# Gathers eight tiles ahead, weights rounded by ScalarE, fetches ahead of a barrier, and small reorderings in a two-layer mixture-of-experts network

## The edit

- GpSimd issues eight gathers before its first scatter, and behind scatter `j` the gather of tile `j + 8` instead of `j + 6`. The buffers stay six.
- The rounded copies of the second layer's weights go from VectorE to ScalarE, at the same tiles.
- The fetches of the first two pairs of the first layer's results stand ahead of the barrier, the others behind it.
- `lanes` is made by 32 comparisons of 128x128 with a scalar for each partition, instead of 4 of 128x1024 with a broadcast operand; the lane numbers are float32 for it.
- In the second layer, the logits of two pairs are computed before the next two are transposed.
- Ahead of the last attention, the first pair is normalised before the moments of the second pair are taken.

```diff
-... lane_of = ... own(f"lane_of_{layer}", [P, R * TOPK], BF16)
+... lane_of = ... own(f"lane_of_{layer}", [P, R * TOPK])
@@ sync
+                for c in range(NCH if layer == 1 else 2):
+                    fetch(sp, c)
                 if layer == 1:
-                    for c in range(NCH):
-                        fetch(sp, c)
@@ gpsimd
-                for j in range(NXG):
+                for j in range(NXG + 2):
                     gather(j)
                 pool.wait_ge(z["idy"], z0["idy"] + 1)
                 for j in range(NT):
                     scatter(j)
-                    if j + NXG < NT:
-                        gather(j + NXG)
+                    if j + NXG + 2 < NT:
+                        gather(j + NXG + 2)
@@ scalar
                     if p + 2 < NT:
                         high(p + 2)
+                    if layer == 0 and 3 <= p < 3 + E:
+                        if p == 3:
+                            act.wait_ge(s_raw3, 16)
+                        act.activation(wHL3[:, p - 3, 0, :], wraw3[:, p - 3, 1, :], ACT.Copy).then_inc(s_h3, 1)
@@ tensor
-                    for c in range(NCH):
-                        pair_transposes(pe, c, c4)
-                    for c in range(NCH):
-                        pe.wait_ge(z["lt"], z0["lt"] + c + 1)
-                        for i in range(4):
-                            x = logits(...)
-                        if c % 2 == 1:
-                            x.then_inc(z["lgp"], 1)
+                    for half in ((0, 1), (2, 3)):
+                        for c in half:
+                            pair_transposes(pe, c, c4)
+                        for c in half:
+                            pe.wait_ge(z["lt"], z0["lt"] + c + 1)
+                            for i in range(4):
+                                x = logits(...)
+                        x.then_inc(z["lgp"], 1)
@@ vector
-                    for q in range(CHK):
-                        some = slice(q * RK // CHK, (q + 1) * RK // CHK)
-                        dve.tensor_tensor(lanes[:, some], lane_of[:, some, None].to_broadcast([P, RK // CHK, P]),
-                                          iotab[:][:, None].to_broadcast([P, RK // CHK, P]), ALU.is_equal).then_inc(z["one"], 1)
+                    for i in range(RK):
+                        x = dve.tensor_scalar(lanes[:, i], iotab[:], lane_of[:, i:i + 1], None, ALU.is_equal)
+                        if i % (RK // CHK) == RK // CHK - 1:
+                            x.then_inc(z["one"], 1)
@@ vector, tiles
-                    if layer == 0 and 3 <= p < 3 + E:
-                        if p == 3:
-                            dve.wait_ge(s_raw3, 16)
-                        dve.tensor_copy(wHL3[:, p - 3, 0, :], wraw3[:, p - 3, 1, :]).then_inc(s_h3, 1)
@@ last attention, sync
-            for c in range(NCH):
+            for c in range(2, NCH):
                 fetch(sp, c)
@@ last attention, vector (summed is combine and then measured: moments and variance)
             summed(0)
-            summed(1)
+            combine(dve, 0, 1)
             pair_apply(dve, 0)
+            measured(1)
             pair_low(dve, 0)
```

More of the change, by code:

```diff
@@ L1000, in experts @@
             parts = own(f"parts_{layer}", [P, 2, R * TOPK], I32)
-            tile_of, lane_of = own(f"tile_of_{layer}", [P, R * TOPK], BF16), own(f"lane_of_{layer}", [P, R * TOPK], BF16)
+            tile_of, lane_of = own(f"tile_of_{layer}", [P, R * TOPK], BF16), own(f"lane_of_{layer}", [P, R * TOPK])
             wtmp = own("wtmp", [P, P]) if layer == 0 else None
@@ L1187, in _ @@
                 else:
-                    for c in range(NCH):
-                        pair_transposes(pe, c, c4)
-                    for c in range(NCH):
-                        pe.wait_ge(z["lt"], z0["lt"] + c + 1)
-                        for i in range(4):
-                            x = logits(row(1, i % 2, 2 * c + i // 2), pair_columns(c)[:, i * P:(i + 1) * P])
-                        if c % 2 == 1:
-                            x.then_inc(z["lgp"], 1)
+                    for half in ((0, 1), (2, 3)):
[4 more added lines that the diff above has]
+                            for i in range(4):
+                                x = logits(row(1, i % 2, 2 * c + i // 2), pair_columns(c)[:, i * P:(i + 1) * P])
+                        x.then_inc(z["lgp"], 1)
                 def ranks(g):
@@ L1839, in finished, with measured @@
                 pair_variance(dve, chv, c, c4)
+            def measured(c):
+                ln_moments(dve, chv, range(S), (2 * c, 2 * c + 1))
+                pair_variance(dve, chv, c)
             def summed(c):
                 combine(dve, 0, c)
-                ln_moments(dve, chv, range(S), (2 * c, 2 * c + 1))
-                pair_variance(dve, chv, c)
+                measured(c)
             summed(0)
-            summed(1)
+            combine(dve, 0, 1)
             pair_apply(dve, 0)
+            measured(1)
             pair_low(dve, 0)
```

## The program it belongs to

```python
t = t + _L2_attn_ref(_ln_t(t), ...)
t = t + _L2_ffn_ref(_ln_t(t), ...)    # 2048 tokens, 8 experts, top 2, gelu, hidden 512
t = t + _L3_attn_ref(_ln_t(t), ...)   # 8 heads of 16, per image
t = t + _L3_ffn_ref(_ln_t(t), ...)    # 8 experts, top 2, silu(x w1) * (x w3), hidden 256
# an expert layer:
top_w, top_idx = jax.lax.top_k(softmax(x @ gate_w), 2)
out = sum over the two experts of top_w * down(act(up(x)))
```

## Where the time went without the edit

| what | us |
|---|---|
| median of 3 runs | 657.54 (657.32 to 657.60) |
| the profiled execution: its time, its span | 658.85, 657.0 |
| PE busy | 523.2 (80%) |
| DVE busy | 442.0 (67%) |
| ACT busy | 274.2 (42%) |
| POOL busy | 291.7 (44%) |
| 78 scatters on POOL (L1091): busy, idle before | 80.7, 55.7 |
| 78 gathers on POOL (L1085): busy, idle before | 75.8, 34.0 |
| 8 comparisons for `lanes` on DVE (L1372), all | 12.9 |
| 8 rounding copies of 128x768 on DVE (L1469), all | 4.6 |

### Its profile

How to read it: one execution, slowest core, us unless ns; L and a number is a source line. 1 busy time by engine, 2 the same in 40 slices (tenths; PEclk the granted TensorE clock), 3 DMA queues, 4 the chain that set the end, 5 groups by cost and what they waited for, 6 DMA issues and landing times. The chain is left out here.

```text
span 657.0 us, 10582 instructions
## 1 busy us (share of the span) xinstructions
PE 523.2 (80%) x3070; PEld 403.0 (61%) x3070; DVE 442.0 (67%) x1266; ACT 274.2 (42%) x714; POOL 291.7 (44%) x272
## 2 busy tenths in 40 slices
PE   9997967996589898999247999999856778777752
PEld 5784555976537787887135877777636445555531
DVE  2737579989783566443178799999996854445435
ACT  4613253102204444444114899999942023333321
POOL 1192457976434677665112111111111257777740
PEclk9797596998579999999655555555555798998995
DMA  5000060000901111111230000000004011111116
GB/s 214 1 0 1 13 243 0 1 2 9 311 8 34 45 45 43 48 45 37 63 82 0 1 2 0 0 0 0 1 2 128 1 36 49 49 52 45 51 37 189
DMA packets 26508, 31.07 MB, mean 47 GB/s; under 512 B 3105, under 2 KB 21538, under 8 KB 26338
## 3 DMA queue, kind: packets, MB, share of 16 engines
q1 hardware_dynamic: 21474, 20.29, 9.6%
q0 software_dynamic: 4992, 10.23, 6.0%
HBM read 20.16 MB, written 10.36 MB: 46 GB/s over the span
## 5 line engine op out<-in xcount | busy, mean ns | idle before, releaser
L1091 POOL DMA_INDIRECT rows_out<-yo,idy x78 | 80.7, 1035 | 55.7 <-DVE yo L1453 45.7
L1085 POOL DMA_INDIRECT xg<-rows_in,idx x78 | 75.8, 972 | 34.0 <-issue 21.9
L1445 DVE TENSOR_TENSOR hidden<-ps,hidden 128x512 fp32r<-128x512 f32 (+1 forms) x78 | 43.3, 555 | 51.9 <-ACT hidden L1154 51.9
L1147 ACT ACTIVATE hraw<-ps 128x512 f32<-128x512 f32 (+1 forms) x78 | 38.3, 491 | 83.9 <-PE ps L1249 83.9
L1270 PE MATMUL ps<-wHL,hidden 128*128 x234 | 69.8, 350 | 1.5 <-DVE yo L1453 0.4
L1140 ACT ACTIVATE xa<-ps 128x128 fp32r<-128x128 f32 x78 | 21.6, 278 | 87.9 <-PE ps L1235 87.8
L1273 PE MATMUL ps<-wHL,hidden 128*128 x234 | 54.4, 232 | 0.0
L1605 ACT ACTIVATE p<-s 128x256 bf16<-128x256 bf16 x128 | 51.6, 414 | 3.4 <-DVE s L1797 2.9
L1270 PEld LDWEIGHTS ps<-wHL,hidden 128*128 128x128 f32 x234 | 44.7, 191 | 9.8 <-issue 9.3
L1247 PE MATMUL ps<-wHL,xa 128*128 x78 | 35.1, 450 | 16.6 <-issue 13.4
L1440 DVE TENSOR_TENSOR hraw<-hraw,ps 128x256 f32<-128x256 f32 x39 | 16.4, 421 | 45.3 <-ACT hraw L1147 45.3
(11 more groups left out here) (286 smaller groups left out, 1398.4 us busy)
## 6 DMA issues: line engine op xcount, KB each, us to landing
wraw<-in_ex SPq DMA_DIRECT2D x2, 2048.0 KB, 10.0
rows_in<-both SPq DMA_DIRECT2D x8, 512.0 KB, 6.2
both<-rows_out SPq DMA_DIRECT2D x16, 256.0 KB, 5.1
wraw<-in_ex SPq DMA_DIRECT2D x1, 3072.0 KB, 12.5
w<-in_pack SPq DMA_DIRECT2D x1, 1582.0 KB, 8.4
xg<-rows_in,idx POOLq DMA_INDIRECT x78, 2.6
rows_out<-yo,idy POOLq DMA_INDIRECT x78, 2.3
xs<-in_x SPq DMA_DIRECT2D x4, 256.0 KB, 4.7
```

Source lines behind the costliest of these rows:

```text
L1085: pool.indirect_dma_start(xg[:, j % NXG, :], None, xs_d[:], bass.IndirectOffsetOnAxis(idx[:, j:j + 1], 0)).then_inc(ld[j % NXG], 16)
L1091: pool.indirect_dma_start(ys_d[:], bass.IndirectOffsetOnAxis(idy[:, j:j + 1], 0), yo[:, j % NYO, :], None).then_inc(st[j % NYO], 16)
L1147: act.activation(hraw[:, j % 2, :], ps[:, HB + j % 2, 0:hid], ACT.Gelu if layer == 0 else ACT.Silu).then_inc(z["act"], 1)
L1445: dve.tensor_tensor(hL[:, j % 2, :], ps[:, HTB + j % 2, 0:hid], hH[:, j % 2, :].bitcast(F32), ALU.subtract).then_inc(z["hL"], 1)
```

## A guess before measuring

GpSimd's two issues a tile were taken to bound the second expert layer, TensorE's work the first. Terms 8 + 3 + 2 + 0.5 + 3 + 1.8 = 18.3 us, taken as 17, gave 640.5 us, range 634 to 648.

## Timing with the edit

The kernel now needs 3.5% less time.

The changed kernel takes 634.11 us (633.09 to 638.01, four runs), the kernel before beside it 657.57 us: a ratio of 0.9652, with a 95% interval of 0.9608 to 0.9696, or 23 us less. The profiled execution took 635.12 us and its span is 633.3 us.

A forecast was written before the change was run, and what follows sets the result against it.

The forecast's parts named there:

- The second layer gains 8 us: Second expert layer: GpSimd's issues run back to back at 2.56 us a tile with gathers eight ahead; 8 us counted of 9.
- the last scatter stays 12.2 us behind the last gather: Second expert layer's tail: last gather would go at 615.1 us, last scatter 12.2 us later at 627.3 instead of 636.75.
- The first layer gains 3 us of the 10 that TensorE's gaps could give: First expert layer: TensorE's own work bounds it; of 10 us of gaps over the stage, 3 us were counted.
- The ceiling of 10 us: First expert layer: TensorE busy 27.2 of 30 us, so at most 2.8 us per 30 can go, 10 us over the stage.
- ScalarE has room for the copies: First expert layer: VectorE loses eight copies that ScalarE has room for; no separate size given.
- Small comparisons save 2 us in the first layer and at most 0.5 in the second: Lane comparisons ahead of the first gather: 32 small ones take some 4.2 us instead of 6.70; second layer at most 0.5.
- The estimate of 0.13 us for one: Lane comparisons: a small one takes about 0.13 us, estimated from 0.87 us for four of twice the width in the attention.
- The bound of 0.5 us in the second layer: Second layer's lane comparisons: GpSimd's row product ends at 521.9 us, so they save 0.5 us at most.
- The fetches ahead of the barrier save 3 us: After the first expert layer: two fetches ahead of the barrier are there when the block opens, saving 3 us.
- Normalising first saves 1.4 us, the split logits 0.4 us: Heads after the first expert layer: normalising pair 0 before pair 1's moments gives 1.4 us, the split logits 0.4 us.
- the forecast of 17 us: Whole kernel: total gain taken as 17 us from terms summing to 18.3, as not every term adds up fully.
- The strongest way to the other side: Small comparisons cost 0.28 us each, copies delay first-layer activations 1 us each, deeper gathers give nothing: 662 us; slower 0.03.

## Review

### Why the time fell by 23 us, and what the forecast had wrong

**The main cause** is that the gathers go out eight tiles ahead of the scatters instead of six. With that alone the kernel took 637.38 us, 0.9691 of the kernel before, 20 of the 23 us; without it, and with all else of the change, it took 653.88 us, 0.9937. It acted on both expert layers: from first to last scatter the first went from 109.3 to 97.0 us and the second from 99.7 to 90.6 us.

How it works can be followed in the chain of waits of the kernel before. These lines are one turn of it in the second layer (start us, us, what; L1453 is a tile's result, L1091 its scatter, L1235 the transpose of a gathered tile and L1247 an up product):

```profile
535.90 0.34 DVE yo L1453
...
537.02 1.00 POOL rows_out L1091
538.02 0.30 issue
538.33 2.53 DMA xg<-rows_in,idx
...
540.90 0.33 PE ps L1235
541.23 0.52 issue
541.75 0.49 PE ps L1247
...
544.06 0.43 DVE yo L1453
```

A result lets its scatter go, the gather follows the scatter in GpSimd's list, its transfer takes 2.5 to 3.5 us, TensorE transposes it, and only then can it go on to the tiles ahead of it. The turn takes 8.16 us (535.90 to 544.06), and in TensorE's list the transpose of tile `j + 6` stands between the down product of `j + 2` and that of `j + 3`, so one turn spans three tiles (the result at 544.06 lets the fourth scatter go, at 544.77): 2.72 us a tile while the ring binds, with scatters 2.62 us apart on average. GpSimd needs 2.57. With eight ahead a turn spans five tiles, by estimate 8.16 / 5 = 1.6 us a tile, and the ring binds nothing any more: GpSimd sets the pace in the second layer, and TensorE in the first (busy 95.9 of 97.0 us), with GpSimd close behind, at 97.01 / 38 = 2.55 us a tile. Other distances bear it out: with the gathers five tiles ahead in the kernel before it took 777.65 us (ratio 1.178), with seven 640.80 (0.972).

The ring is not the whole of the second layer's gain. With gathers alone moved, 61 issues stand between the first scatter and the last gather (31 scatters and 30 gathers) where there were 65, and they take 1.28 us each when they stand back to back (78.27 us). 65 of them would take 83.4 us, and the kernel before took 87.5: about 4 of the 9.2 us are waits of the ring that went, and about 5 are the four issues that no longer stand there. For the first layer no turn of the ring is followed here; that late gathers held it up is shown by the kernel with deep gathers alone, which has the layer's whole gain (96.97 us from first to last scatter). The Trainium skill, page Perfetto Trace Analysis, section DMA Instruction — SWDGE (GPSIMD), states that the profiler's end of such an issue is the end of generating descriptors and not of moving the data; the trace agrees, as the gather's own row has 0.97 us and its transfer 2.5 to 3.5 us. It is the transfer that stands in the ring.

The steps of the forecast (640.5 us, 634 to 648, against 634.11 us), one by one:

- *The second layer gains 8 us, for GpSimd will run back to back from the first scatter, and the last scatter stays 12.2 us behind the last gather.* Right. The stretch from first to last scatter shrank by 9.2 us, where the working gave 9.4, and the 12.2 us came out to the tenth. The first scatter came 1.7 us later behind the first gather (12.58 us against 10.86), and the filler matmuls ahead of the tiles (ten records in the trace) took 6.95 us instead of 4.93, with the granted clock at 0.65 of full speed instead of 0.92; 7.5 us are left.
- *The first layer gains 3 us of the 10 that TensorE's gaps could give, as part of them, the issue gaps, stay.* Wrong, and the step that failed: the term was 12.3 us. The ceiling of 10 us, read from TensorE's busy share (27.2 of 30 us), was itself too low. The gaps fell from 10.1 to 1.1 us, and 3.3 us more came out of the busy time: each matmul took as long as before (summed one by one 178.4 and 178.3 us), but the time in which at least one ran fell from 99.2 to 95.9 us, so they overlap more where none waits. And of that ceiling seven tenths were given up, as the gaps marked "issue" (5.9 us in 14 waits, against 2.8 us in 5 that named the gather's transfer) were taken for a cost of TensorE's own list. With deep gathers alone both kinds vanished; with the rounding copies moved alone 5.7 us in 15 waits marked "issue" stayed; with the gathers five tiles ahead there were 7.4 us in 17 of them, beside 16 waits for the transfers. They were a consequence of late gathers. That a late transpose keeps TensorE's list from running ahead, so that the loads of the expert's number are no longer hidden, would fit, but is only argued; in the second layer waits of that kind stay (14.0 us in 34) where TensorE has time for them.
- *ScalarE has room for the copies.* Right: its copy takes 0.84 us instead of VectorE's 0.58 and delays nothing that the stage shows; but moving them made no difference that can be measured, 658.57 us or 0.9999 of the kernel before (0.9976 to 1.0023).
- *Small comparisons save 2 us in the first layer and at most 0.5 in the second.* Wrong in sign: they cost 0.6 us in each (7.31 us against 6.70, 6.75 against 6.17). The estimate of 0.13 us for one, from operations of twice the width in the attention, was low: in the first layer the one that ran beside GpSimd's product took 2.27 us and the other 31 about (7.31 - 2.27) / 31 = 0.163 us. A wide one takes about (6.70 - 3.29) / 3 = 1.14 us for eight, 0.142 us each. The forecast also set the 6.70 us of the wide ones, about 2 us of which are a wait beside GpSimd's product, against a time for the small ones without that wait. The bound of 0.5 us in the second layer had no ground either: the product ended there at 521.91 us, 2.2 us before the comparisons did (524.13). With the wide ones put back the changed kernel took 631.11 us, 0.9600 of the kernel before (0.9573 to 0.9627), against 0.9652 (0.9608 to 0.9696) with the small ones.
- *The fetches ahead of the barrier save 3 us.* Right: 3.75 us. The time from the last scatter to the first sum was 11.45 us with them behind the barrier and 7.70 us with two ahead of it, in the kernel that had all but the deep gathers as well.
- *Normalising first saves 1.4 us, the split logits 0.4 us.* The first is right, 1.4 us. The second was worth more: the mask of the second half is ready 1.0 us sooner (16.7 us after the last moments begin, 17.8 before).

The two wrong steps partly cancel (9.3 us too little in the first layer, 3.7 us too much at the comparisons), and the time lies 0.1 us inside the low edge of the range; two of the four runs are below it (633.09 and 633.10 us). That the number fell inside is luck: the forecast of 17 us had the second layer's mechanism, and not the first layer's. The strongest way to the other side (small comparisons at 0.28 us, copies that delay the activations, transfers that collide) did not come: the transfers took 2.4 to 3.9 us with a median of 2.6, as before (2.5 to 3.5, median 2.6).

### What to carry to other kernels

Where one engine issues both the stores of results and the loads of new tiles, the distance between them closes a ring: measure one turn from result to result in the chain of waits, divide it by the tiles that it spans (here the distance less three), and compare that with the busiest engine's time a tile. If it is larger, more distance takes the waits out, until the engine's time is reached. Beyond that it still pays where the issuing engine sets the pace, as each further tile takes one store and one load out of the stretch between the first store and the last load: from seven to eight ahead the second layer went from 93.28 to 90.59 us, and the first, where TensorE sets the pace, from 96.98 to 96.97. Here no further buffer was needed, as a gather waits for its buffer to come free. And gaps of an engine with no named cause should be counted with the named waits beside them, as they may vanish together: here they were 5.9 of 8.7 us. The gaps are not the ceiling either, where pipelined matmuls overlap: 12.3 us came out of a stretch with gaps of 10.1.

### What the runs showed of the hardware

- The first comparison for `lanes` took 2.27 us in the small form (median 0.243 us) and 3.29 us in the wide form (median 1.47 us), each while GpSimd's product ran from 185.25 to 187.81 us (184.36 to 186.92 in the other); the small one ended at 187.87 us, with the product. The view of the comparisons' line in the changed kernel (duration in ns, least, median, most):

```profile
L1375 DVE TENSOR_SCALAR lanes<-iotab,lane_of x64: 240/243/2265, 185.6 to 507.2; 128x128 bf16<-128x128 bf16 x64
```

  The first wide one ended 1.07 us behind the product (187.99 against 186.92 us), where a later one takes 1.14. The Trainium skill, page SBUF — State Buffer, section Who interferes with whom, states that VectorE and GpSimd share one pair of ports as an exclusive lock, and that of two instructions that need it the first to issue keeps it to its end while the other blocks. The trace agrees in the first layer: by estimate from these times about 2 us of each form's time is this wait (2.27 - 0.24 and 3.29 - 1.14), and neither form saves it.
- In the second layer GpSimd's same product, in four parts, took 4.92 us beside wide comparisons (its parts 0.71 to 1.69 us) and 2.96 us beside small ones (0.71 to 0.95 us). That GpSimd is the one that waits there would fit, but isn't shown. The shorter product was of no use, as it ended ahead of the comparisons either way.
- In the first layer scatters took up to 1.71 us to issue instead of 0.99 while VectorE formed low parts of the weights (0.95 us each, at 236.04, 239.00, 242.28 and 245.62 us; scatters of 1.64, 1.37, 1.71 and 1.65 us at 236.21, 239.43, 242.38 and 245.78). Seven of the 39 took over 1.2 us in the kernel before, six with the rounding copies moved alone, and one with deep gathers alone; the 39 together took 42.3, 42.0 and 39.8 us. That is up to 2.6 us of what the first layer gained, and how much of it the end shows is open.
- TensorE's granted clock was lower where it idled more: with gathers five ahead it was busy 20.36 of 30 us in a stretch of the first layer and was granted 0.83 on average, where it was granted 1.00 at 27.2 busy with six ahead. That a ring which leaves TensorE waiting lengthens itself in this way would follow, but no run tests it apart.
